# Linear attention: the last head pair written out, its token sums by turning, and the turned rows copied first at the beginning

**Trace summary.** How to read it: one execution, slowest core, us unless ns; L and a number is a source line. 1 busy time by engine, 2 the same in 40 slices (tenths; PEclk the granted TensorE clock), 3 DMA queues, 4 the chain that set the end, 5 groups by cost and what they waited for, 6 DMA issues and landing times. The chain is left out here.

```text
span 2859.9 us, 50146 instructions
## 1 busy us (share of the span) xinstructions
PE 2632.6 (92%) x17194; PEld 2116.4 (74%) x17194; DVE 1702.2 (60%) x3305; ACT 1415.5 (49%) x2613; POOL 785.4 (27%) x802
## 2 busy tenths in 40 slices
PE   7899999979979999899999999999999999985573
PEld 6444444448758888689999999999899998984452
DVE  6688888726678888665555455454555555448321
ACT  6477777766558878544333333333333333337310
POOL 3521212210052222122222222222222222223574
PEclk9799999989989999899999999999999999986665
DMA  8964645030055555422222222222222222224476
GB/s 250 213 109 64 83 70 80 14 101 3 4 195 190 191 178 190 133 49 61 62 53 60 51 58 51 62 49 52 59 51 58 51 59 53 51 65 148 113 172 125
DMA packets 413693, 263.14 MB, mean 92 GB/s; under 512 B 258064, under 2 KB 375728, under 8 KB 404720
## 3 DMA queue, kind: packets, MB, share of 16 engines
q1 hardware_dynamic: 405216, 245.69, 33.9%
q0 software_dynamic: 8256, 14.52, 3.0%
HBM read 183.93 MB, written 80.40 MB: 92 GB/s over the span
## 5 line engine op out<-in xcount | busy, mean ns | idle before, releaser
L1783 POOL TENSOR_TENSOR lin_o2sum<-lin_o2sum,lin_o 128x512 f32<-128x512 f32 x128 | 184.8, 1443 | 938.1 <-ACT lin_o L1847 938.1
L737 DVE TENSOR_REDUCE score_pm<-score_SM 128x1 f32<-128x512 f32 (+3 forms) x608 | 364.3, 655 | 80.7 <-PE score_SM L597 47.8
L691 ACT ACTIVATE score_PR<-score_SE 128x512 f32<-128x512 f32 (+1 forms) x640 | 309.7, 558 | 106.3 <-PE score_SE L625 102.7
L2099 DVE TENSOR_TENSOR C_acc<-lin_OUT,C_acc 128x512 f32<-128x512 f32 x240 | 165.2, 691 | 229.1 <-PE lin_OUT L1965 227.6
L1921 PE MATMUL lin_PJ<-C_XH,lin_WH 128*128 128x512 f32 x774 | 254.3, 410 | 2.1 <-DVE C_XL L2127 2.1
L1824 ACT ACTIVATE lin_qT<-lin_PJ 128x512 f32<-128x512 f32 x129 | 77.0, 597 | 357.0 <-PE lin_PJ L1921 357.0
L597 PE MATMUL score_SM<-A_KR,A_QR 96*128 96x512 bf16 (+3 forms) x768 | 229.9, 341 | 12.5 <-DVEq L81 9.9
L1921 PE MATMUL lin_PJ<-C_XL,lin_WH 128*128 128x512 f32 x774 | 241.0, 392 | 0.0
L1921 PE MATMUL lin_PJ<-C_XH,lin_WL 128*128 128x512 f32 x774 | 239.9, 391 | 0.0
L2137 DVE STREAM_TRANSPOSE lin_kblk<-lin_kT 128x512 f32<-128x512 f32 x113 | 80.4, 711 | 224.4 <-ACT lin_kT L1828 224.4
L625 PE MATMUL score_SE<-A_QR,A_KR 99*128 99x512 bf16 (+3 forms) x768 | 210.5, 330 | 2.0 <-ACT score_PR L691 1.5
(11 more groups left out here) (366 smaller groups left out, 6502.1 us busy)
## 6 DMA issues: line engine op xcount, KB each, us to landing
experts_sq<-B_roots SPq DMA_DIRECT2D x64, 1024.0 KB, 4.7
k_turned<-lin_kblk SPq DMA_DIRECT2D x113, 256.0 KB, 2.0
lin_krow<-k_turned SPq DMA_DIRECT2D x452, 64.0 KB, 2.4
A_QR<-q_parts SPq DMA_DIRECT2D x96, 128.0 KB, 6.4
A_KR<-k_parts SPq DMA_DIRECT2D x96, 128.0 KB, 6.8
kept_GU<-L_ffn_gate_up_proj SPq DMA_DIRECT2D x48, 192.0 KB, 3.1
v_rows<-inp_vt SPq DMA_DIRECT2D x32, 256.0 KB, 4.2
A_V<-v_rows SPq DMA_DIRECT2D x16, 512.0 KB, 10.9
```

The costliest lines, as they stand in the source:

```text
L691: nc.scalar.activation(PR[:, st % BUFS, h, 0:width], SE[:, e % RING, 0:width], ACT.Exp, scale=SCALE)\
L737: nc.vector.tensor_reduce(pm[:, n % 2, h0:h0 + nh, t, k0 // CHUNK], SM[:, count % RING, 0:nh * nk].rearrange("p (h k) -> p h k", h=nh), AX ...
L1783: nc.gpsimd.tensor_tensor(o2sum[:, c], o2sum[:, c], o2[:], ALU.add).then_inc(pool_sum, 1)
L2099: nc.vector.tensor_tensor(dst, OUT[:, half], dst, ALU.add).then_inc(dve_acc[half], 1)
```

**Old kernel.**

| what | us |
|---|---|
| median of three runs | 2860.54 (2857.72 to 2862.09) |
| profiled execution, its own time | 2861.59 |
| its span | 2859.9 |
| TensorE busy in the span | 2632.6 (92%) |
| VectorE busy | 1702.2 (60%) |
| ScalarE busy | 1415.5 (49%) |
| GpSimd busy | 785.4 (27%) |

**Computes.**

```python
qkv = jax.nn.silu(hidden_states @ w_qkv)          # hidden_states: the layer-normed rows
q, k, v = jnp.split(qkv, 3, axis=-1)
...                                               # 16 heads of width 128
def step(kv, blk):
    qi, ki, vi = blk
    inter = jnp.einsum('bhld,bhde->bhle', qi * q_decay, kv)
    qk = jnp.einsum('bhld,bhmd->bhlm', qi, ki) * diag_decay
    intra = jnp.einsum('bhlm,bhme->bhle', qk, vi)
    kv = block_decay * kv + jnp.einsum('bhld,bhle->bhde', ki * k_decay, vi)
    return (kv, inter + intra)
...
o = o.transpose(0, 2, 1, 3).reshape(b, n, H * D)
var = jnp.mean(jnp.square(o), axis=-1, keepdims=True)
o = o * jax.lax.rsqrt(var + EPS) * rms_weight
o = jax.nn.sigmoid(hidden_states @ w_gate) * o
return o @ w_out
```

**Modification.**

- The last pair (`HP - 1`) is written out with `last=True` on ScalarE, TensorE, VectorE and SyncE: it loads, splits and projects nothing for a next pair. GpSimd's loop is as it was.
- The 32 products with `ones` go. For each block TensorE turns `o2sum` of the block into the score bank `S` (4 transposes) and VectorE reduces it along the free axis to four columns of `rs`: for blocks 0 to 6 inside the last pair, for block 7 behind it. TensorE's next score product of an odd unit waits for that reduction.
- ScalarE loads the table of Sqrt at the end of the last pair's last unit.
- At the beginning ScalarE copies the turned rows of block 0 (`high`) before it normalizes those of block 1 and loads the table; VectorE does the first half of the weights, their rest, and `low` before the second half; TensorE turns row group 2 after the first query and key projections.

```diff
-            head_pair(HP - 1, 0)
+            head_pair(HP - 1)                                  # SyncE: nothing loaded for a next pair
...
             roots(1)
+            for n in range(KD):
+                high(n)
             make_rows(1)
             act.preload_act_table(ACT.Silu)
-            for n in range(KD):
-                high(n)
             qk(0, 0)
...
+                    elif last:
+                        gated_high(i)
+                        square(i)
+                        act.preload_act_table(ACT.Sqrt)
                     else:
                         weights_high(g + 1)
...
+            def turn_sums(c, i):
+
+                pe.wait_ge(pool_sum, done((HP - 1) * TURNS + 2 * c + 1))
+                pe.wait_ge(dve_sd, done(i))
+                for b in range(B4):
+                    ins = nc.tensor.transpose(S[:, b, :], o2sum[:, c, b, :], ident[:])
+                ins.then_inc(pe_sum, 1)
+
...
-            for n in range(AHEAD):
+            for n in range(KD):
                 turn_rows(n)
             pe.wait_ge(dve_xl, KD)
             project_qk(0, 0, 0, 0)
+            turn_rows(KD)
             project_v(0, 0, 0, 0)
...
+                    if last and c and j:
+                        pe.wait_ge(dve_rsum, c)
                     pe.wait_ge(act_k, done(i))
...
+                    if last and c and j == 0:
+                        turn_sums(c - 1, i)
...
+                    elif last:
+                        output(i, g, j)
+                        turn_sums(c, i)
                     else:
 
                         project_qk(i + 1, 0, 0, g + 1)
...
-            with pe.Fori(1, HP) as g:
-                head_pair(g, False)
-
-            pe.wait_ge(memsets, 1)
-            pe.wait_ge(pool_sum, done(H * NBLK - 1))
-            pe.wait_ge(act_v, done(H * NBLK + 1))
-            VS = VP[:].rearrange("p b l -> p (b l)")
-            for b in range(B4):
-                for c in range(NBLK):
-                    t = b * NBLK + c
-                    ins = nc.tensor.matmul(VS[:, t:t + 1], o2sum[:, c, b, :], ones[:, 0:1], start=True, stop=True)
-            ins.then_inc(pe_sum, 1)
+            with pe.Fori(1, HP - 1) as g:
+                head_pair(g)
+            head_pair(HP - 1, last=True)
...
-            for part in range(2):
-                first_weights(part)
+            first_weights(0)
             weights_low(0, 0)
             for n in range(KD):
                 low(n)
+            first_weights(1)
             weights_low(0, 1)
...
+            def token_sums(c):
+
+                dve.wait_ge(pe_sum, c + 1)
+                nc.vector.tensor_reduce(rs_v[:, :, c, :], S[:], AX.X, ALU.add).then_inc(dve_rsum, 1)
+
...
+                    if last and c and j == 0:
+                        token_sums(c - 1)
-                    if (c, j) == (LAST, 1):
+                    if (c, j) == (LAST, 1) and not last:
                         weights_low(g + 1, 0)
                         weights_low(g + 1, 1)
...
-            dve.wait_ge(pe_sum, 1)
-            nc.vector.tensor_scalar(rs[:], VP[:].rearrange("p b l -> p (b l)")[:, 0:TILES], 1.0 / HD, 1.0e-6,
-                                    ALU.mult, ALU.add).then_inc(mean_ready, 1)
+            head_pair(HP - 1, last=True)
+            token_sums(LAST)
+            dve.wait_ge(dve_rsum, NBLK)
+            nc.vector.tensor_scalar(rs[:], rs[:], 1.0 / HD, 1.0e-6, ALU.mult, ALU.add).then_inc(mean_ready, 1)
```

More of the change, by code:

```diff
@@ L1614, in linear_attention_phase @@
         dec = ph.sb("dec", [P, 2, 2, BLK])
-        ones = ph.sb("ones", [P, 2])
         o2sum = ph.sb("o2sum", [P, NBLK, B4, BLK])
@@ L1642, in linear_attention_phase @@
         VP = ph.ps("VP", [P, 2, 2 * DH])
-        (w_in, wo_in, wo_scaled, woh_ready, act_goh, dve_gol, rms_in, dec_loaded, x_in, dec_ready, wh_ready, wl_ready, wo_ready, memsets, sum_set,
+        (w_in, wo_in, wo_scaled, woh_ready, act_goh, dve_gol, rms_in, dec_loaded, x_in, dec_ready, wh_ready, wl_ready, wo_ready, dve_rsum, sum_set,
          pe_q, pe_k, pe_v, pe_g, pe_s, pe_o, pe_kv, pe_out0, pe_out1, pe_sum,
@@ L1646, in linear_attention_phase @@
          dve_sd, dve_kd, dve_kv, dve_go, dve_acc0, dve_acc1, mean_ready, root_ready) = ph.sems(
-            "w_in wo_in wo_scaled woh_ready act_goh dve_gol rms_in dec_loaded x_in dec_ready wh_ready wl_ready wo_ready memsets sum_set "
+            "w_in wo_in wo_scaled woh_ready act_goh dve_gol rms_in dec_loaded x_in dec_ready wh_ready wl_ready wo_ready dve_rsum sum_set "
             "pe_q pe_k pe_v pe_g pe_s pe_o pe_kv pe_out0 pe_out1 pe_sum "
@@ L1662, in linear_attention_phase @@
         x_v = X[:].rearrange("p (b c) n -> p b c n", b=B4)
+        rs_v = rs[:].rearrange("p (b c o) -> p b c o", b=B4, o=1)
         EARLY = 3
@@ L1729, in _, with head_pair @@
             key_rows(0, 0, 0)
-            def head_pair(g, following):
+            def head_pair(g, following=None):
                 for c, j in itertools.product(range(NBLK), range(2)):
@@ L1735, in head_pair @@
                     if (c, j) == (LAST, 1):
-                        key_rows(g + 1, 0, 0)
+                        if following is not None:
+                            key_rows(g + 1, 0, 0)
                     elif c1 < LAST:
                         key_rows(g, c1, j1)
-                    elif (c1, j1) == (LAST, 0):
+                    elif (c1, j1) == (LAST, 0) and following is not None:
                         sp.wait_ge(dec_ready, g + 1)
@@ L1753, in _ @@
                 head_pair(g, g + 1)
-            head_pair(HP - 1, 0)
+            head_pair(HP - 1)
             sp.wait_ge(later_in, 16 * len(later))
-            sp.wait_ge(w_in, 64 * (HP + 1))
-            sp.wait_ge(wo_in, 16 * (HP + 1))
-            sp.wait_ge(dec_loaded, 16 * (HP + 1))
+            sp.wait_ge(w_in, 64 * HP)
+            sp.wait_ge(wo_in, 16 * HP)
+            sp.wait_ge(dec_loaded, 16 * HP)
             sp.wait_ge(x_in, 16)
[L1760 to L1763, removed]
+            for j in range(2):
+                sp.wait_ge(k_out[j], 16 * (HP * LAST + 1))
+                sp.wait_ge(k_in[j], 16 * QUADS * (HP * LAST + 1))
         @block.gpsimd
@@ L1866, in _, with head_pair @@
             make_rows(2)
-            def head_pair(g, first):
+            def head_pair(g, first=False, last=False):
                 for c, j in itertools.product(range(NBLK), range(2)):
@@ L1904, in head_pair @@
                         values(i + 2, 0, 1)
-            head_pair(0, True)
-            with act.Fori(1, HP) as g:
-                head_pair(g, False)
+            head_pair(0, first=True)
+            with act.Fori(1, HP - 1) as g:
+                head_pair(g)
+            head_pair(HP - 1, last=True)
             act.wait_ge(mean_ready, 1)
@@ L2047, in head_pair @@
                         project_v(i + 2, 0, 1, g + 1)
-            head_pair(0, True)
-            with pe.Fori(1, HP) as g:
-                head_pair(g, False)
-            pe.wait_ge(memsets, 1)
-            pe.wait_ge(pool_sum, done(H * NBLK - 1))
-            pe.wait_ge(act_v, done(H * NBLK + 1))
-            VS = VP[:].rearrange("p b l -> p (b l)")
-            for b in range(B4):
-                for c in range(NBLK):
-                    t = b * NBLK + c
-                    ins = nc.tensor.matmul(VS[:, t:t + 1], o2sum[:, c, b, :], ones[:, 0:1], start=True, stop=True)
-            ins.then_inc(pe_sum, 1)
+            head_pair(0, first=True)
+            with pe.Fori(1, HP - 1) as g:
+                head_pair(g)
+            head_pair(HP - 1, last=True)
         @block.vector
         def _(dve):
-            nc.vector.memset(ones[:], 1.0).then_inc(memsets, 1)
             give_credit(dve, dve_sd, dve_kd, dve_go, dve_gol, dve_acc0, dve_acc1)
@@ L2156, in _, with head_pair @@
             weights_out(0, (slice(0, 1), slice(1, 2)))
-            dve.wait_ge(memsets, 1)
-            def head_pair(g, first):
+            def token_sums(c):
+                dve.wait_ge(pe_sum, c + 1)
+                nc.vector.tensor_reduce(rs_v[:, :, c, :], S[:], AX.X, ALU.add).then_inc(dve_rsum, 1)
+            def head_pair(g, first=False, last=False):
                 for c, j in itertools.product(range(NBLK), range(2)):
@@ L2218, in head_pair @@
                             variances(2)
-                    if (c, j) == (LAST, 1):
+                    if (c, j) == (LAST, 1) and not last:
                         weights_out(g + 1, [bass.ds((h + 1 + k) % H, 1) for k in range(2)])
-            head_pair(0, True)
-            with dve.Fori(1, HP) as g:
-                head_pair(g, False)
-            dve.wait_ge(pe_sum, 1)
-            nc.vector.tensor_scalar(rs[:], VP[:].rearrange("p b l -> p (b l)")[:, 0:TILES], 1.0 / HD, 1.0e-6,
-                                    ALU.mult, ALU.add).then_inc(mean_ready, 1)
+            head_pair(0, first=True)
+            with dve.Fori(1, HP - 1) as g:
+                head_pair(g)
+            head_pair(HP - 1, last=True)
```

(3 more changed lines are left out.)

**Predicted.** TensorE was taken to bound the phase, with work behind the last unit costing in full. Terms -14.7 + 3.9 - 1.5 = -12.3 us took 2860.5 to 2848.2 us, 8 in 10 between 2844.5 and 2853.

**Outcome.** New time over old: 0.9968, so close to no change.

| | before | changed |
|---|---|---|
| median of 8 runs each, us | 2860.97 | 2851.82 |
| lowest to highest, us | 2857.72 to 2862.43 | 2849.46 to 2852.47 |
| span of the profiled execution, us | 2859.9 | 2850.0 |
| instructions | 50146 | 49881 |

The ratio is 0.9968, with a 95% interval of 0.9958 to 0.9978: 9.15 us less, where 12.3 had been forecast.

What follows compares the result with a forecast made beforehand.

Steps and rivals of the forecast that it cites:

- The end takes away 14.7 us: Behind the last unit: without next-pair projections and products with ones, reciprocal done at about 2552.7 instead of `rs` ready at 2567.38.
- Seven groups of transposes cost 3.9 us, the reductions nothing: Inside the last pair: seven groups of four transposes at 0.60 us, at most 4.2, likely 3.9; reductions fill VectorE's idle time.
- the feared 14 us: Strongest counter-case, last pair: odd units' score products wait about 2 us each over seven blocks; total then about 2862 us.
- The beginning gives 2.1 us and keeps 1.5: Phase start: first projection at about 1199.6, 2.1 us earlier; third transpose group takes 0.6 us in TensorE's stream, leaving 1.5.
- all that is added is the transposes' own length: In the last pair, work added to TensorE's stream costs its own length: 3.9 us, the only added cost summed there.

**Why the prediction was right in direction and range, and 3 us short.**

The change made the kernel 9.15 us faster (2860.97 to 2851.82 us), mainly because work behind the last unit went: from the last unit's masked scores to the reciprocal of the roots it now takes 11.5 us instead of 25.0. The forecast was 2848.2 us, between 2844.5 and 2853. It had summed up 12.3 us. What it never looked at cost 4.7 us: with the small tile of ones gone, the following tiles' addresses moved. That the total still came out in the range is partly luck, since a gain of 2.0 us that was not in the sum either, and transposes 0.8 us cheaper than forecast, made up for more than half of the 4.7.

- **The end takes away 14.7 us.** The mechanism was right, the size 1.2 us too large in this pair of traces: 13.5 us. The forecast gave the last output product and the last transposes 2.1 us together, the pace before the change. Without the projections for a next pair TensorE idles 2.6 us ahead of them, and from 2553.6 to 2557 us its granted clock is 0.51, the 1.2 GHz level; they took 3.7 us. Both tails vary with the moment at which the clock falls. In the three kernels with the new end it fell 0.0, 0.8 and 1.1 us after that output product began, and the tail took 11.5, 11.0 and 10.8 us; in the four that keep the old end it fell 14.1 to 16.8 us behind the last unit's masked scores, and the tail took 26.5 down to 24.1 us, shortest where the fall was latest. So the 1.2 us are not a fixed price. Taken apart: with the last pair written out and nothing done for a next pair, but the products with ones kept, the kernel took 2854.8 us; with the sums by transposes as well 2852.6, and that includes the cost of the moved tiles.
- **Seven groups of transposes cost 3.9 us, the reductions nothing.** The mechanism was right, the size 0.8 us too large: each group made its unit 0.43 to 0.46 us longer, 3.1 us in all. The forecast had sized it by the busy time of one group, 0.60 us, but matmuls overlap, and what a group adds to a full stream is less. The reductions did cost nothing: the units without transposes kept the 10.58 us of the loop, so no score product waited for one, and the feared 14 us didn't come.
- **The beginning gives 2.1 us and keeps 1.5.** The first projection came 2.28 us earlier. Of this the changed kernel's trace keeps about 1.0: 2.0 at the first masked scores (22.17 us behind the phase's start instead of 24.13), and then 1.0 is lost where the first keys wait for their way through memory, which took 3.7 us instead of 2.0. In the traces of three kernels with the new beginning the second masked scores come 36.0 to 36.4 us behind the phase's start, in five with the old one 36.4 to 37.9, so some 1 us was kept on the average. With the beginning alone changed the median fell by 1.7 us, with a ratio (0.9986 to 1.0005) that doesn't exclude zero, so the times alone don't show this gain.
- **Not in the sum: the turn of the loop.** Writing out the last pair takes away one jump back, at which VectorE stood 3.28 us and the masked scores came late. Net this gave 2.0 us in the trace (2.9 at the passage, 0.9 returned in the next unit). The Trainium skill, "Runtime: NRT & Kernel Launch", section "Instruction fetch mechanics", says that a taken branch whose target lies outside the instruction pages held forces a fetch before the engine goes on. The trace agrees in so far as the 3.28 us stand as time in which VectorE waited for nothing that the profile shows, and waits of that kind of 2.7 us or more stand on it in this phase only where it jumps back (one of 2.23 us stands in the first pair, which is straight code). That they are fetches isn't shown.
- **Not in the sum, and the step that failed: that all that is added is the transposes' own length.** Removing the 8-byte tile moved `o2sum`, `qT`, `kT`, `v` and the others behind it 32 bytes lower, from multiples of 64 to odd multiples of 32. In units 1 to 13 of every pair this costs 0.045 us, about 0.045 x 104 = 4.7 us. The changed kernel with an unused tile in that place took 2848.1 us, its units 10.53 us instead of 10.58; the kernel before with only that tile allocated last took 2866.3 against 2861.8 us, its units 10.58. Those two runs show from both sides that the shift is the cause. The weights' tiles stand at odd multiples of 32 in every one of these kernels, so that the multiple of 64 as such is what counts isn't shown. The Trainium skill, "SBUF — State Buffer", section "Operand start alignment", asks of an fp32 operand only a start at a multiple of 4 bytes, a rule about what is legal. Both placements meet it, and the runs show that they still differ in pace.

These terms sum to -13.5 + 3.1 - 1.0 - 2.0 + 4.7 = -8.7 us, and the medians differ by 9.15. The two profiled executions alone can't be matched term by term that closely: in the changed one VectorE's stall at the five other turns of the loop came out longer (3.0 to 3.6 us against 2.7 to 3.1), 2.3 us in all, and the phases ahead of this one and behind it, where nothing was changed, ran 3.2 us shorter. The kernel with the unused tile is the cleaner witness: from the phase's start to the reciprocal it takes 1365.9 us against 1379.4 before, and its median is 13.6 us lower. With the addresses restored the gain is thus 1.3 us above the 12.3 us of the forecast: the missing 2.0 us of the loop's turn and the cheaper transposes outweigh the smaller gains at the end and at the beginning.

What stays open is by what way the shift costs time. Of a unit's stretches the one with the query and key projections grows most, in the fifth pair by 0.03 us (first projection behind the scores to the first product with the masked scores), the others by 0.01 or less; but those projections read and write only tiles whose addresses didn't move. That points to other engines' traffic on the moved tiles beside them and doesn't show it.

**What to carry to other kernels.**

A tile taken out of the middle of an allocation moves all that follow: when a small change costs a little everywhere, in loops that it doesn't touch, compare the interval between two far apart instructions of the same kind first, then put the old addresses back with an unused tile. The last pass of a loop is worth writing out where it prepares a pass that never comes, and it saves the jump back as well. What is left behind it is short work after a wait; here it ran wholly or in part at TensorE's lower clock, and its price lies between the two levels.

**What the runs showed of the hardware.**

- The start addresses of fp32 tiles changed the pace of a loop that TensorE bounds: 10.53 us a unit with the tiles from `o2sum` on at multiples of 64 bytes (five kernels), 10.58 with them 32 bytes lower (three kernels), in runs on two chips. Only these two placements were run, and the tiles of the weights stood at odd multiples of 32 in both.
- A wait of 2.6 us at a granted clock of 1.00 was followed by a fall to the 1.2 GHz level in all four kernels that have it. In the changed kernel the fall came at once (products 0.21 us apart instead of 0.12); with the products with ones kept it came 1.6 us after TensorE went on, behind the whole output product; in the other two, 0.8 and 1.1 us after. The kernel before has no such wait, and there it fell 2.8 us into the products with ones.
- The jump back of a long loop body cost VectorE 2.7 to 3.6 us at each of the turns, in the kernel before and in the changed one.
